# The second LayerNorm's apply step on GpSimd instead of VectorE, one subtile at a time

## The edit

The apply step `(x - mean) * rstd` of the second LayerNorm, a `tensor_scalar` over 128x1024 f32 in place, goes from VectorE to GpSimd, in all chunks. The grouping of four subtiles is dropped: each subtile now runs statistics, square root, reciprocal, apply and store before the next one's statistics, in the last chunk as before. The stores stay where they were: on GpSimd's queue, and in the last chunk on SyncE's for subtiles 1 and 3.

```diff
-            ln2ve = {}
-            def ln_tail(s, st_eng="gpsimd", batch=False):
+            def ln_tail(s, st_eng="gpsimd"):
...
-                ln2ve[s] = o_ve
-                if batch and s < NSUB - 1:
-                    return
-                group = list(range(NSUB)) if batch else [s]
-                stds = {}
-                for s2 in group:
-                    sb = SB2(s2)
-                    stds[s2] = p.add("scalar",
...
-                for s2 in group:
-                    sb = SB2(s2)
-                    o_rs = p.add("vector",
...
-                    o_ap = p.add("vector",
-                                 lambda e, s2=s2, sb=sb: e.tensor_scalar(
-                                     x1p(c, s2), x1p(c, s2),
...
+                o_std = p.add("scalar",
+                              lambda e, sb2=sb2: e.activation(
+                                  stats[:, sb2 + 5:sb2 + 6], stats[:, sb2 + 4:sb2 + 5],
+                                  AF.Sqrt),
+                              deps=[o_ve], tag="std2_%d_%d" % (c, s))
+                o_rs = p.add("vector",
+                             lambda e, sb2=sb2: e.reciprocal(
+                                 stats[:, sb2 + 6:sb2 + 7], stats[:, sb2 + 5:sb2 + 6]),
+                             deps=[o_std], tag="rs2_%d_%d" % (c, s))
+                o_ap = p.add("gpsimd",
+                             lambda e, s=s, sb2=sb2: e.tensor_scalar(
+                                 x1p(c, s), x1p(c, s),
+                                 stats[:, sb2 + 2:sb2 + 3],
+                                 stats[:, sb2 + 6:sb2 + 7],
+                                 ALU.add, ALU.mult),
+                             deps=[o_rs], tag="ap2_%d_%d" % (c, s))
+                ci = c * NSUB + s
+                o_st = dma(st_eng, out_h[:, ci:ci + 1, :],
...
                 for s in range(NSUB):
-                    ln_tail(s, batch=True)
+                    ln_tail(s)
```

More of the change, by code:

```diff
@@ L805, in ln_tail @@
-                for s2 in group:
-                    sb = SB2(s2)
-                    o_rs = p.add("vector",
-                                 lambda e, sb=sb: e.reciprocal(
-                                     stats[:, sb + 6:sb + 7], stats[:, sb + 5:sb + 6]),
-                                 deps=[stds[s2]], tag="rs2_%d_%d" % (c, s2))
-                    o_ap = p.add("vector",
-                                 lambda e, s2=s2, sb=sb: e.tensor_scalar(
-                                     x1p(c, s2), x1p(c, s2),
[L814 to L823, removed]
+                o_std = p.add("scalar",
[3 more added lines that the diff above has]
+                              deps=[o_ve], tag="std2_%d_%d" % (c, s))
@@ L825, in ffn @@
+                ci = c * NSUB + s
+                o_st = dma(st_eng, out_h[:, ci:ci + 1, :],
+                           x1p(c, s).rearrange("p (one d) -> p one d", one=1),
+                           deps=[o_ap], tag="stx%d_%d" % (c, s))
+                store_ops.append(o_st)
+                x1_free[(c % 2, s)] = o_st
             allsubs = list(range(NSUB))
```

## The computation

```python
def _layernorm(x, axis=-1, eps=1e-5):
    m = jnp.mean(x, axis=axis, keepdims=True)
    v = jnp.var(x, axis=axis, keepdims=True)
    return (x - m) / jnp.sqrt(v + eps)

x = _layernorm(x + attn(x))              # q, k, v projections, decayed scan, output projection
gate = jnp.einsum('bsd,hd->bsh', x, wg)  # wg, wu: 3072 x 1024, int8 values / 127
up = jnp.einsum('bsd,hd->bsh', x, wu)
h = silu(gate) * up
x = _layernorm(x + jnp.einsum('bsh,dh->bsd', h, wd))
```

## Where the time went without the edit

| What | Before |
| --- | --- |
| Time, median of 3 runs | 2495.25 us (lowest 2494.82) |
| Profiled execution, its own time | 2495.71 us |
| Its span on the slowest core | 2493.7 us |
| Spans of the 8 cores | 2478.7 to 2493.7 us |
| Mean granted TensorE clock | 0.970 to 0.973 |
| TensorE matmuls busy | 2273.4 us (91%) |
| VectorE busy | 538.1 us (22%) |
| ScalarE busy | 346.8 us (14%) |
| GpSimd busy | 257.0 us (10%) |

### Its profile

The page is one execution under the profiler, slowest core; times in us unless marked ns, Lnnn a source line. Parts: engine busy times, 40 slices in busy tenths (PEclk is TensorE's granted clock), DMA queues, the critical chain, the costliest instruction groups (busy, mean ns, idle before and its releaser), DMA issues.

```text
span 2493.7 us, 30431 instructions; the slowest of 8 cores (2478.7 to 2493.7 us)
## 1 busy us (share of the span) xinstructions
PE 2273.4 (91%) x11217; PEld 1080.5 (43%) x11429; DVE 538.1 (22%) x1082; ACT 346.8 (14%) x567; POOL 257.0 (10%) x244
## 2 busy tenths in 40 slices
PE   3642999999999999999999999999999999989996
PEld 2321444444454444444444444444444444434442
DVE  2400213222132123032132122122131221221002
ACT  1200112011110112011110112011120111001100
POOL 0000110011100111011100111011100111001100
PEclk9775999999999999999999999999999999999998
DMA  6996222322133222322123122232212221232212
GB/s 115 144 126 110 68 77 72 89 95 72 50 98 110 68 73 77 99 91 68 59 85 118 60 77 81 68 115 68 76 39 89 94 68 52 63 123 70 83 47 80
DMA packets 62389, 206.78 MB, mean 83 GB/s; under 512 B 7123, under 2 KB 7123, under 8 KB 60644
## 3 DMA queue, kind: packets, MB, share of 16 engines
q1 hardware_dynamic: 55748, 152.07, 19.9%
q0 software_dynamic: 6496, 52.76, 9.8%
HBM read 206.90 MB, written 35.65 MB: 97 GB/s over the span
## 4 chain that ended last, share of the span: by engine, by line
PE 81%; DMA 9%; DVE 4%; another core or an unknown queue 2%; issue 2%; ACT 1%; DVEq 0%; POOL 0%; ACTq 0%; POOLq 0%; SPq 0%
PE pb L648 24%; PE pb L632 24%; PE pb L738 24%; DMA wu_s<-wuT 3%; DMA wg_s<-wgT 2%; PE pb L308 2%; PE pb L471 2%; DMA wd<-wd_s 1%; DMA out<-x 1%; PE pb L551 1%; PE pb L275 1%; DMA xA<-x 1%; PE pb L341 1%; DVE junk L782 1%
## 5 line engine op out<-in xcount | busy, mean ns | idle before, releaser
L648 PE MATMUL pb<-x1Th,wu 128*128 128x512 bf16 x1487 | 566.4, 381 | 87.3 <-DVE htmp L665 87.3
L632 PE MATMUL pb<-x1Tl,wg 128*128 128x512 bf16 x1536 | 582.1, 379 | 9.4 <-issue 4.3
L648 PE MATMUL pb<-x1Tl,wu 128*128 128x512 bf16 x1536 | 584.8, 381 | 2.6
L738 PE MATMUL pb<-wd,hTl 128*128 128x512 bf16 x1528 | 579.0, 379 | 4.4 <-DMA wd<-wd_s 0.7
L738 PE MATMUL pb<-wd,hTh 128*128 128x512 bf16 x1458 | 552.5, 379 | 17.3 <-DVE htmp L665 9.2
L632 PE MATMUL pb<-x1Th,wg 128*128 128x512 bf16 x1444 | 547.7, 379 | 0.7 <-ACT sg L658 0.7
L665 DVE SCALAR_TENSOR_TENSOR htmp<-pb,sg 128x512 f32<-128x512 f32 x192 | 132.7, 691 | 1192.7 <-PE pb L648 987.0
L680 POOL TENSOR_TENSOR hTl<-htmp,hTh 128x512 bf16<-128x512 f32 x192 | 229.7, 1196 | 1092.0 <-ACT hTh L673 1066.7
L648 PEld LDWEIGHTS pb<-x1Th,wu 128*128 128x128 bf16 x1536 | 150.9, 98 | 271.1 <-issue 91.5
L738 PEld LDWEIGHTS pb<-wd,hTh 128*128 128x128 bf16 x1528 | 149.3, 98 | 202.9 <-issue 33.2
L673 ACT CAST hTh<-htmp 128x512 bf16<-128x512 f32 x192 | 118.6, 618 | 845.0 <-DVE htmp L665 845.0
(11 more groups left out here) (127 smaller groups left out, 1061.7 us busy)
## 6 DMA issues: line engine op xcount, KB each, us to landing
wg<-wg_s SPq DMA_DIRECT2D x96, 512.0 KB, 3.4
wu<-wu_s SPq DMA_DIRECT2D x96, 512.0 KB, 3.5
wd<-wd_s SPq DMA_DIRECT2D x192, 256.0 KB, 2.7
out<-x POOLq DMA_DIRECT2D x30, 512.0 KB, 3.1
xA<-x POOLq DMA_DIRECT2D x4, 2048.0 KB, 8.5
xB<-x POOLq DMA_DIRECT2D x4, 2048.0 KB, 9.6
wd_s<-wdT POOLq DMA_DIRECT2D x1, 6144.0 KB, 56.3
wg_s<-wgT POOLq DMA_DIRECT2D x1, 4608.0 KB, 42.6
```

Source lines behind the costliest of these rows:

```text
L632: lambda e, off=off, dc=dc, xsrc=xsrc, rot=rot, xi=xi: e.matmul(PS[rot][:, 0:512], wg[:, off:off + 128], xsrc[:, dc * CHUNK:(dc + 1) * CHUNK],
L648: lambda e, off=off, dc=dc, xsrc=xsrc, rot=rot, xi=xi: e.matmul(PS[rot][:, 512:1024], wu[:, off:off + 128], xsrc[:, dc * CHUNK:(dc + 1) * ...
L738: lambda e, hc=hc, s=s, par=par, hsrc=hsrc, xi=xi, pbase=pbase: e.matmul(PS[pbase + s // 2][:, (s % 2) * 512:(s % 2 + 1) * 512], hsrc[:, h ...
```

## A guess before measuring

TensorE was taken to bound the kernel (91% busy), waiting on GpSimd's store queue at the last boundary. That boundary and the tail summed to -3.5 to +3.3 us, likeliest about -1.5, giving 2494 us, range 2488 to 2502.

## Measured

New time over old: 0.9978, so close to no change.

The changed kernel takes 2490.02 us against 2495.7 us before (medians). The ratio is 0.9978 with a 95% interval of 0.9972 to 0.9985: faster by 0.22%, or 5.5 us, well within 2% and beyond the measurement's uncertainty. Executions that a lower granted clock on one die made longer are left out of the ratios and of the experiments' medians, except for two milder ones in the experiments (2505.4 us of the kernel before, 2527.8 us of the kernel with the apply alone moved), which move the ratios there more than the medians.

What follows compares the result with a forecast made beforehand.

Steps and rivals of the forecast that it cites:

- What binds, and where: Boundary before the last chunk: GpSimd waits for each output store, four take 16.8 us before hTl; TensorE lost 7.8 us.
- The size of that term: Boundary before the last chunk: first hTl 2.2 us earlier for an apply of 1.3 us, 1.8 us later for 2.3.
- The sum: Whole kernel, last boundary and final tail together: -3.5 us to +3.3 us, likeliest about -1.5 us.
- The six other boundaries: Six padded chunk boundaries: the change gives nothing there.
- The 6.4 us of spare time: After the first chunk: htmp done at 516.8, wanted by TensorE at 523.2; the five boundaries like it taken as the same.
- the prediction's slow case: Applies of, say, 4 us: last boundary loses 8.6 us, tail 8.5, six others 2.7 each; in all 33 us, 2528 us.
- The apply's time: Each apply on GpSimd: 1.2 us to an upper bound of 2.3 us, taken as 1.3 to 1.8 us.
- The tail: Final tail: VectorE saves 0.9 us per subtile; fourth apply ends near 2489.2 (1.3 us apply) or 2492.0 (2.3), against 2490.4.
- The way to slower: GpSimd's applies far longer, say 4 us, for instance because two engines get in each other's way in SBUF; 33 us lost.
- the 2528 us case: Whole kernel with applies of, say, 4 us: 33 us lost over last boundary, tail and six other boundaries.
- the last chunk's term: Last boundary: first hTl at 2234.0 + 4X for apply time X, 2.2 us earlier for X = 1.3.

## Looking back

### Why the prediction was right in its range and short on the gain

- **Main cause.** The kernel got 5.5 us faster because the subtiles are no longer grouped by four, so that the first output store is issued 8.0 us after the second down pass's first evacuation (VectorE's first read of the pass's result) instead of 13.7. GpSimd waits for each output store to land, and only after four stores comes the next chunk's first `hTl`, which lets `htmp` and with it the up matmuls go on. The place is the last chunk, from that evacuation in the seventh chunk to the one in the eighth: 258.9 us before, 253.6 after (means of the 8 cores, as all times of the last chunk here). With the grouping dropped and the apply left on VectorE it took 255.5 us, 3.4 us less than before, and the whole kernel 2.8 us less (medians; ratio 0.9979, 0.9961 to 0.9997). With the apply moved and the grouping kept it took 263.1 us, and the kernel was slower (1.0034, 1.0008 to 1.0061). With the kernel before left as it was, but for GpSimd's wait for its stores, it took 248.7 us (0.9962, 0.9945 to 0.9980). So the move is harmful alone, and worth another 1.9 us of the last chunk once the grouping is gone. (The median of the kernel before was 2490.7 us in that set of runs.)

- **What binds, and where: right.** The prediction put the change's effect in GpSimd's serial queue at the boundary before the last chunk, the only one with no attention matmuls to fill the wait. TensorE's wait of 7.8 us for `htmp` there was gone in the changed kernel (0.6 and 0.9 us were left on two cores), and the last chunk fell from 258.9 to 253.6 us. Taking the store waits out of the kernel before shortened it to 248.7 us and no other part by as much.

- **The size of that term: wrong, the step that failed.** The prediction let `hTl` come 2.2 us earlier for an apply of 1.3 us (2.6 us for the 1.19 us that it took) and took that for the gain; `hTl` came 4.6 us earlier, and the last chunk got 5.3 us shorter. The sum carried the 16.8 us of the four stores over whole, from the first one's issue to `hTl`; in the changed kernel the four stores took 12.5 us, added up from each one's issue to the next instruction. Two smaller errors went the other way: the hand-over from an apply to its store took 0.56 us instead of 0.1 (1.8 us for four), and the first apply began 0.35 us later than reckoned. In the kernel before the first store took 6.2 us from its issue to the next, the others about 3.5. It was issued at 2224.64, just ahead of a weight load at 2224.75 on SyncE's queue, and its packets moved behind the load's: its first packet came 3.4 us after its issue, where an undisturbed store's came after 1.1. Issued 5.7 us sooner it met no load: from its issue to the next instruction it took 3.1 us.

  That the load is the reason, and not VectorE's applies, which ran at the same time, two cores of the changed kernel show. This load was issued 13.8 us after the evacuation on every core and in every kernel. On six cores the second store was issued 0.5 to 0.8 us ahead of it and landed in 3.0 to 3.7 us, and the first `hTl` came 25.8 to 26.8 us after the evacuation, against 30.0 to 31.2 before. On the two others it was issued within 0.05 us of the load and landed in 5.3 and 5.4 us, close to the 5.5 to 5.9 us before, though VectorE had no apply to do; there `hTl` came at 29.0 and 29.3, and the last chunk was 255.2 us, against 252.4 to 254.1 on the six. One of the two, second store and the apply behind it:

```profile
2211.32 0.56 POOL L193 DMA_DIRECT2D out<-x  x1 [0.56 <-DVE stats L775]
2216.83 1.18 POOL L801 TENSOR_SCALAR x<-x,stats 128x1024 f32<-128x1024 f32 x1 [4.96 <-DMA out<-x]
```

  The issues of the second and third store, and the load's, in the timelines of the kernel before:

```profile
2230.85 0.53 POOL L193 DMA_DIRECT2D out<-x  x1 [5.53 <-DMA out<-x]
2234.28 0.53 POOL L193 DMA_DIRECT2D out<-x  x1 [2.90 <-DMA out<-x]
```

```profile
2224.75 0.32 SPq L193 DMA_DIRECT2D wu<-wu_s  x1
```

  The DMA queues there (packets, MB, share of 16 engines), first from 2224.6 to 2228 us, then from 2228 to 2230.4 us; q1 carries the load, q0 the store. The load moved first and the store after it:

```profile
q1 hardware_dynamic: 114, 0.47, 57.4%
```

```profile
q0 software_dynamic: 144, 0.52, 53.4%
q1 hardware_dynamic: 30, 0.06, 6.2%
```

- **A second wait in the same place was not in the sum.** Ungrouped, VectorE waits for ScalarE's square root in every subtile and does the reciprocal before it goes on, 0.7 us more for each, and one variance pass, run beside an apply, took 0.6 us longer. So the fourth square root and the silu behind it come 2.6 us later (16.2 us after the evacuation instead of 13.6), and TensorE's wait for silu grew from 0.7 to 3.3 us. It falls before the old one, so TensorE reaches the up matmuls later (the more so since its granted clock is 0.50 behind the wait), and `htmp` is ready by then. What is left is not the old wait less the time that `hTl` gained, as the prediction reckoned, but roughly the larger of two delays that overlap. With the apply on VectorE this wait was 5.5 us, with GpSimd free of its store waits 4.4 us. This is where the move to GpSimd does help, since it takes 0.9 us of VectorE out of each subtile: the last chunk was 255.5 us with the apply on VectorE and 253.6 us with it on GpSimd. The tail gives 0.7 us of that back. On the slowest core the two waits together fell from 8.5 to 3.3 us, on the mean of the 8 from 8.5 to 3.7.

- **The six other boundaries: right that they gained nothing there.** The 6.4 us of spare time, read at the first of them and taken for all, was 4.1 to 7.2 us over the six and the 8 cores, and the first `hTl` came earlier there, not later, by 2.1 us in the mean. In the prediction's slow case, with applies of 4 us, its own terms (8.6 us later, 6.4 spare) give 2.2 us lost at each, not 2.7; the forecast does not hang on it.

- **The apply's time: right at the low end.** The range from 1.2 to 2.3 us was bounded from the 1.156 us of a two-input pass over 512 elements; it measured 1.22 us (median 1.19) for one input and 1024 elements. The Trainium skill, "GPSIMD Engine Reference", section "Engine selection", calls one-input work roughly line-rate, and the trace agrees in part: the time per element is about half that of the two-input pass, but VectorE did the same apply in 0.81 us.

- **The tail: wrong sign.** Predicted -1.2 us for this apply, measured +0.7. The last apply ended 19.4 to 19.7 us after the first evacuation of the tail, nearly as before (19.8), so VectorE's 0.9 us per subtile bought almost nothing: the hand-over from the apply to the store took 0.56 us on GpSimd, not the 0.1 us reckoned, the fourth apply waited for the third store, and the third variance pass was stretched from 1.28 to 1.9 us (2.13 on the profiled core). With the store waits taken out of the changed kernel the tail was 22.6 us, so they are worth 1.1 us of it. And the prediction took the end of the last apply for the end of the kernel. VectorE's last instruction, which waits for the stores, ended 22.7 us after the evacuation before and 22.8 to 23.0 after, but the changed kernel closes with GpSimd's own DRAIN, 5.3 us long, which ends 4.0 us after the last apply, at 23.4 to 23.7 us; before, with no apply on GpSimd, it had ended at 20.7:

```profile
L131 POOLq DRAIN  x1: 5255/5255/5255, 2483.6 to 2483.6; - x1
```

- **The way to slower, a long apply or two engines in each other's way, came true in small.** The interference is there, but it fell on VectorE's passes: 8 of 32 variance passes of the changed kernel were longer than 1.5 us instead of 1.28, one of them at the last boundary (1.87 us). The applies themselves stayed at 1.18 to 1.45 us, not the 4 us that the 2528 us case needed. The Trainium skill, "GPSIMD Engine Reference", section "Specifications", says that GpSimd's SBUF interfaces contend with VectorE instructions that have two SBUF inputs; the variance pass reads `x` twice, and the trace agrees.

- **How near the number came.** The measured time lies in the stated range, whose lower end it nearly reached; the forecast of 1.5 us of gain was short by 4 us. For an apply of 1.3 us its sum gave 3.5 us of gain, 2 us short of the measured 5.5, and that nearness is in part luck: the last chunk's term was 3.1 us too small, the tail's 1.9 us too favourable, and 1.0 us came in the chunk before, where the sum had nothing.

### What to carry to other kernels

When an engine issues stores and waits for each to land, count the stores as its work, and look at what stands behind them in its queue. Here starting the series sooner was worth 3.4 us of the last chunk and not waiting 10.2 us, while moving an instruction to that engine, alone, cost 4.3.

Before shortening a wait, look for the next one that the same edit lengthens: what is left is roughly the larger of the two. A duration of a transfer is a row of its moment; before carrying it to another time, look which other transfer was issued beside it. And when a change has two parts, try each alone and each with the bottleneck taken away: here the move is good only with the grouping gone, and once the engine no longer waits for its stores, both parts together cost 3.6 us.

### What the runs showed that was not expected

A wait of TensorE cost more than its length. The granted clock by stretch (window, us, busy times of the engines, PEclk, DMA share, GB/s) behind the 7.8 us wait of the kernel before, and in the same kernel without store waits:

```profile
2228.00:2235.00 7.00, 6.95 (x33) 3.14 (x32) 0.38 (x1) 1.22 (x2) 1.07 (x2) 1.00 0.39 158
2243.60:2247.00 3.40, 3.40 (x9) 1.16 (x10) 0.69 (x1) 1.63 (x3) 1.15 (x1) 0.50 0.00 0
2247.00:2254.00 7.00, 6.95 (x29) 2.97 (x29) 0.69 (x1) 1.92 (x4) 2.31 (x2) 0.86 0.26 75
```

```profile
2220.00:2230.00 10.00, 9.31 (x44) 4.01 (x42) 4.71 (x10) 3.87 (x6) 4.84 (x6) 1.00 0.74 264
2230.00:2240.00 10.00, 10.00 (x48) 4.57 (x47) 1.30 (x2) 2.43 (x4) 2.31 (x2) 1.00 0.34 105
```

The clock stood at 0.50 (1.2 GHz) after the wait and was at full 2.4 GHz before it. Against the 248.7 us of the last chunk without the store waits (0.7 us of waiting for silu, no stretch at half clock behind it), the chunk was longer by this much (means of the 8 cores):

| Kernel | Longer by | More waiting for silu and `htmp` | Rest |
| --- | --- | --- | --- |
| Before | 10.2 us | 7.8 us | 2.4 us |
| Changed | 5.0 us | 3.0 us | 2.0 us |
| Grouping dropped, apply on VectorE | 6.8 us | 4.8 us | 2.0 us |
| Grouping kept, apply on GpSimd | 14.5 us | 12.5 us | 2.0 us |
| Changed, no store waits | 5.9 us | 3.7 us | 2.2 us |

So some 2 us came on top each time, whether the wait was 3 or 13 us, and none after the 0.7 us wait. That the half clock accounts for all of it was not tested by itself. It goes with the spread of the cores in the changed kernel: on four of them the clock stood at 0.50 for 3.4 us, and the last chunk took 252.4 to 252.8 us; on the other four for 6.8 us, and it took 254.1 to 255.2.

Also, the chunk before the last boundary (second down pass of the sixth to that of the seventh) was 288.5 us in all three kernels with the apply on VectorE and 287.6 to 288.0 us in all three with it on GpSimd, though its FFN and attention work is the same. Of that, 0.7 us lies in two places where VectorE paused 0.35 us in its own queue before and not after; why, no run here shows. The spans of the 8 cores fall in two groups some 10 to 12 us apart in every kernel; that was not looked into.
